# Adjacency stage of a graph network: GpSimd takes one of VectorE's products, SP the release of TensorE, ScalarE the stores

## The chip, the cores and the metric

One Trainium2 chip, one core. The metric is the device time of one execution of the whole kernel in microseconds (us); the median of three runs stands for a kernel.

## The reference

Four graph layers run one behind the other on 3125 nodes with 16 features and 100000 edges. Only the third, a graph convolution in four layers, concerns the change. Cut to what matters:

```python
src = concat([edge_index[0], arange(n)])
dst = concat([edge_index[1], arange(n)])
w = concat([edge_attr, full((n,), 2.0)])
deg = segment_sum(w, dst)
norm = rsqrt(deg)[src] * w * rsqrt(deg)[dst]
for w_i, b_i in layers:
    h = x @ w_i
    x = segment_sum(norm[:, None] * h[src], dst) + b_i
```

The sum over edges is the same linear map in all four layers. The kernel therefore writes it out once as a dense matrix of edge weights, node by node, and multiplies by it four times.

## The kernel before

The kernel is a row of stages, each a block in which the five engines run programs of their own and meet by semaphores; a stage ends when all its engines have ended. The function `adjacency` (L576) is the stage that fills the dense matrix. It lies between 4,904 and 5,474 us of the profiled execution.

Edges lie in slots, 128 to a tile, sorted by the block of 128 nodes at either end. There are 1408 tiles, worked off in 176 batches of 8. For a batch VectorE makes, with 128 slots on the partitions and 8 x 128 columns (1,024 elements in a partition, bf16):

- `now` (L640): the batch's five fields, copied out of the list,
- `near` (L642): a one-hot of one end, by comparing the field with a row of column numbers,
- `hot` (L643): a one-hot of the other end, in the same way,
- `heavy` (L646): three products of `near` with the edge weight's three bf16 parts, k = 0, 1, 2, which together carry the float32 weight.

All are double-buffered: before batch n VectorE waits that TensorE has done batch n-2 (`done`). The wait on `near_s` ahead of the products is for its own `near`. The last product raises `hot_s`.

TensorE multiplies `hot` by the three `heavy` of each tile, 24 matmuls in a batch, and adds into a window of PSUM whose place it loads from a table (L694). It waits for `hot_s`, and for each tile for `freed`, which GpSimd raises: GpSimd only loads another table (L678) and waits until ScalarE has emptied the bank that the tile writes to (`evac`, L682 and L683). ScalarE goes through 25 strips of 7 banks; when the last tile of a bank is in (`done`), it copies the bank to `whole` (L664), and then zeros over the bank (L666). SP stores each `whole` to `near` in HBM (L605). The matrix is read back by the next stages.

The loops of VectorE, TensorE and GpSimd go through `batches`, which unrolls the first and last batches and loops over the others two at a time.

Of the kernel before, what the change touches and what calls it, by code (L numbers as in the profile page):

```python
# [5 lines left out]
ALU = mybir.AluOpType  # L6
# [7 lines left out]
P = 128  # L14
N, E, D = 3125, 100000, 16
NB = -(-N // P)
# [17 lines left out]
COUNTED = "the tables are counted on chip from node indices and cut to the last block"  # L34
# [9 lines left out]
BT = 8  # L44
NT2 = -(-(E // P + NB * NB) // (2 * BT)) * 2 * BT
SLOTS2 = NT2 * P
WIDTH_SLOTS = 32
GROUPS = -(-NB // 4)
# [527 lines left out]
def adjacency(nc, m):  # L576

    total = NT2 // BT
    with ExitStack() as ctx:
        sb, ps, sem = makers(nc, ctx, "adj")  # L580
        rec, fld = sb("rec", [P, NT2, 2]), sb("fld", [P, 5, NT2], BF16)
        rest = sb("rest", [P, NT2])
        iota, zeros = sb("iota", [P, P, 2], BF16), sb("zeros", [P, 512])
        now = sb("now", [P, 2, 5, BT], BF16)
        hot, near = sb("hot", [P, 2, BT // 2, P, 2], BF16), sb("near", [P, 2, BT // 2, P, 2], BF16)
        heavy = sb("heavy", [P, 2, 3, BT // 2, P, 2], BF16)
        whole = sb("whole", [P, GROUPS, 512])
        table, marks = sb("table", [1, 2, NT2], I32), sb("marks", [1, NB, 8], I32)
        tables_in = sem("tables_in")
        sums = ps("sums", [P, 8 * 512])  # L590
        names = ("rec_in", "step", "now_s", "near_s", "hot_s", "done", "evac", "copied", "cleared", "freed")
        rec_in, step, now_s, near_s, hot_s, done, evac, copied, cleared, freed = map(sem, names)
        saved = [sem(f"saved{k}") for k in range(GROUPS)]
        block = ctx.enter_context(nc.Block())

        @block.sync
        def _(sp):
            sp.dma_start(rec[:, :, :], m.slots2[0:SLOTS2, :].rearrange("(q t) k -> q t k", q=P)).then_inc(rec_in, 16)
            sp.dma_start(table[:, :, :].rearrange("o k t -> o (k t)"), m.table_dram.rearrange("k t -> (k t)")[None, :]).then_inc(tables_in, 16)
            sp.dma_start(marks[:, :, :].rearrange("o s k -> o (s k)"), m.marks_dram[None, :]).then_inc(tables_in, 16)  # L600

            def store(s):
                for k in range(GROUPS):
                    sp.wait_ge(copied, GROUPS * s + k + 1)
                    sp.dma_start(m.near[bass.ds(s, 1), :, k * 512:(k + 1) * 512].rearrange("o q c -> q (o c)"),  # L605
                                 whole[:, k, :]).then_inc(saved[k], 16)

            store(0)
            with sp.Fori(0, NB - 1) as i:
                store(i + 1)  # L610
            for k in range(GROUPS):
                sp.wait_ge(saved[k], 16 * NB)

        @block.vector
        def _(dve):
            nc.vector.memset(zeros[:, :], 0.0).then_inc(cleared, 1)
            nc.vector.tensor_copy(iota[:, :, :], m.iota_row[:, :, None].to_broadcast([P, P, 2]))
            dve.wait_ge(rec_in, 16)
            ends = rec[:, :, :].bitcast(BF16)
            w = rec[:, :, 1]  # L620
            nc.vector.tensor_copy(fld[:, 0, :], ends[:, :, 0])
            nc.vector.tensor_copy(fld[:, 1, :], ends[:, :, 1])
            nc.vector.tensor_copy(fld[:, 2, :], w).then_inc(step, 1)
            dve.wait_ge(step, 1)
            nc.vector.tensor_tensor(rest[:, :], w, fld[:, 2, :], ALU.subtract).then_inc(step, 1)
            dve.wait_ge(step, 2)
            nc.vector.tensor_copy(fld[:, 3, :], rest[:, :]).then_inc(step, 1)
            dve.wait_ge(step, 3)
            nc.vector.tensor_tensor(fld[:, 4, :], rest[:, :], fld[:, 3, :], ALU.subtract).then_inc(step, 1)
            dve.wait_ge(step, 4)  # L630
            wide = [P, BT // 2, P, 2]
            columns = iota[:, None, :, :].to_broadcast(wide)

            def spread(h, k):
                return now[:, h, k, :].rearrange("q (a t) -> q a t", t=2)[:, :, None, :].to_broadcast(wide)

            def turn(q, h):
                n = 2 * q + h
                wait(dve, done, (n - 1) * BT)
                nc.vector.tensor_copy(now[:, h, :, :], fld[:, :, bass.ds(n * BT, BT)]).then_inc(now_s, 1)  # L640
                dve.wait_ge(now_s, n + 1)
                nc.vector.tensor_tensor(near[:, h], spread(h, 1), columns, ALU.is_equal).then_inc(near_s, 1)  # L642
                nc.vector.tensor_tensor(hot[:, h], spread(h, 0), columns, ALU.is_equal)  # L643
                dve.wait_ge(near_s, n + 1)
                for k in range(3):
                    last = nc.vector.tensor_tensor(heavy[:, h, k], spread(h, 2 + k), near[:, h], ALU.mult)  # L646
                last.then_inc(hot_s, 1)

            batches(dve, total, 3, 1, turn)

        @block.scalar
        def _(act):
            act.wait_ge(cleared, 1)
            act.wait_ge(tables_in, 32)

            def strip(s):
                _, until = nc.values_load_multi_w_load_instructions(marks[0:1, bass.ds(s, 1), :].rearrange("o s k -> o (s k)"),
                                                                    engines=[mybir.EngineType.Activation], min_val=0, max_val=NT2,
                                                                    skip_runtime_bounds_check_because=COUNTED)
                for k in range(GROUPS):  # L660
                    act.wait_ge(done, until[k] & 2047)
                    if not isinstance(s, int):
                        act.wait_ge(saved[k], 16 * s)
                    nc.scalar.copy(whole[:, k, :], sums[:, k * 512:(k + 1) * 512]).then_inc(copied, 1)  # L664
                    act.wait_ge(copied, GROUPS * s + k + 1)
                    nc.scalar.copy(sums[:, k * 512:(k + 1) * 512], zeros[:, :]).then_inc(evac, 1 if k < GROUPS - 1 else 2)  # L666

            strip(0)
            with act.Fori(0, NB - 1) as i:
                strip(i + 1)  # L670

        @block.gpsimd
        def _(pool):
            pool.wait_ge(tables_in, 32)

            def turn(q, h):
                n = 2 * q + h
                _, cleared_by = nc.values_load_multi_w_load_instructions(  # L678
                    table[0:1, 1, bass.ds(n * BT, BT)], engines=[mybir.EngineType.Pool], min_val=0,
                    max_val=(NB - 1) * (WIDTH_SLOTS + 1), skip_runtime_bounds_check_because=COUNTED)  # L680
                for j in range(BT):
                    pool.wait_ge(evac, cleared_by[j] & 511)  # L682
                    pool.sem_inc(freed, 1)  # L683

            batches(pool, total, 1, 1, turn)

        @block.tensor
        def _(pe):
            clear(nc, m, sums[:, :]).then_inc(evac, 8)
            pe.wait_ge(tables_in, 32)  # L690

            def turn(q, h):
                n = 2 * q + h
                _, at = nc.values_load_multi_w_load_instructions(  # L694
                    table[0:1, 0, bass.ds(n * BT, BT)], engines=[mybir.EngineType.PE], min_val=0,
                    max_val=(WIDTH_SLOTS - 1) * P, skip_runtime_bounds_check_because=COUNTED)
                pe.wait_ge(hot_s, n + 1)
                for j in range(BT):
                    pe.wait_ge(freed, n * BT + j + 1)
                    for k in range(3):  # L700
                        last = nc.tensor.matmul(sums[:, bass.ds(at[j], P)], hot[:, h, j // 2, :, j % 2], heavy[:, h, k, j // 2, :, j % 2], start=False,  # L701
                                                stop=True, skip_group_check=True)
                    last.then_inc(done, 1)

            batches(pe, total, 1, 1, turn)
# [487 lines left out]
def batches(eng, total, first, last, body):  # L1193

    assert (total - first - last) % 2 == 0 and first % 2 == 1
    for n in range(first):
        body(n // 2, n % 2)
    with eng.Fori(0, (total - first - last) // 2) as i:
        body(i + first // 2, 1)
        body(i + first // 2 + 1, 0)  # L1200
    for n in range(total - last, total):
        body(n // 2, n % 2)
# [1155 lines left out]
```

## Time and profile before

| | us |
|---|---|
| median of 3 runs (7813.29 to 7814.69) | 7814.04 |
| the profiled execution's own time | 7800.33 |
| its span in the trace | 7798.6 |
| stretch with this stage's batches | 4904.7 to 5473.4 |
| VectorE busy over the span | 5828.1 (75%) |
| TensorE matmuls busy over the span | 5672.4 (73%) |
| GpSimd busy over the span | 4339.3 (56%) |
| ScalarE busy over the span | 1632.8 (21%) |

PE is TensorE's matmul, PEld its weight load, DVE VectorE, ACT ScalarE, POOL GpSimd, SP SyncE. A q behind the name is the engine's sequencer, which loads registers, waits, and issues DMAs; that is not counted as busy. L with a number is a line of the kernel. The granted clock is TensorE's, as a share of 2.4 GHz.

### The profile page before, as it was taken

The numbers are of one execution on the slowest core, as the hardware profiler recorded it, in microseconds if no ns is written. First come the engines' busy times: TensorE is split into PE (matmuls) and PEld (weight loads), VectorE is DVE, ScalarE is ACT, GpSimd is POOL, SyncE is SP. The second block draws the span as 40 slices with busy tenths as digits, with TensorE's granted clock in tenths as the row PEclk, the third lists the DMA queues.
The fourth block names the chain that finished last, engine by engine and source line by source line (L and its number), as shares of the span: only waits on it lengthen the run. The fifth ranks groups of instructions, "written<-read, shape, count | busy, mean of one in ns | idle before, by whom it ended". The sixth has DMA issues, their size and how long they took to land. (4 is left out here: it accounts for less than half of the span.)

```text
span 7798.6 us, 120454 instructions
## 1 busy us (share of the span) xinstructions
PE 5672.4 (73%) x33569; PEld 3858.9 (49%) x33570; DVE 5828.1 (75%) x11466; ACT 1632.8 (21%) x2705; POOL 4339.3 (56%) x4159
## 2 busy tenths in 40 slices
PE   5444445644446888886999996555497899999999
PEld 4333334544444555554555553344243566666555
DVE  8666664943335999998999998999100688888998
ACT  1111110110002555552222222341000222222000
POOL 3777777777775777774777776000000677776000
PEclk7555555555557999998999998999798555555999
DMA  4222223311112333333111111220655111111000
GB/s 138 62 65 64 62 64 92 98 40 37 37 36 56 85 83 84 84 83 46 43 44 43 44 43 27 93 110 39 226 195 228 31 32 32 32 32 27 0 0 1
DMA packets 488640, 514.24 MB, mean 66 GB/s; under 512 B 250662, under 2 KB 393904, under 8 KB 478457
## 3 DMA queue, kind: packets, MB, share of 16 engines
q1 hardware_dynamic: 345050, 446.67, 18.1%
q0 software_dynamic: 132160, 43.32, 5.3%
q10 hardware_dynamic: 11232, 21.73, 0.9%
q8 instruction: 110, 1.80, 0.1%
q14 instruction: 88, 0.72, 0.0%
HBM read 415.04 MB, written 96.23 MB: 66 GB/s over the span
## 5 line engine op out<-in xcount | busy, mean ns | idle before, releaser
L1241 POOL DMA_INDIRECT sh_ring<-node,sh_idx x832 | 853.9, 1026 | 1502.5 <-DVE sh_idx L1965 1244.5
L1490 POOL DMA_INDIRECT slots<-sm_rec,sm_row x832 | 899.4, 1081 | 383.1 <-issue 211.6
L1317 POOL DMA_INDIRECT mx_ring<-node,mx_idx x832 | 862.1, 1036 | 319.2 <-issue 222.8
L892 POOL DMA_INDIRECT mid_ring<-typed,mid_idx x832 | 870.3, 1046 | 258.9 <-issue 253.3
L570 POOL DMA_INDIRECT slots<-rank_staged,rank_row_i x800 | 826.6, 1033 | 284.4 <-issue 262.1
L520 PE MATMUL rank_found<-rank_next_sb,rank_hot_hi_t 25*125 25x128 f32 x1600 | 374.3, 422 | 613.3 <-ACT rank_next_sb L498 610.0
L1600 PE MATMUL sm_sums<-sm_both,sm_hot 128*128 128x512 f32 x1664 | 787.8, 596 | 0.4 <-DVE sm_both L1521 0.2
L1097 PE MATMUL mid_sums<-mid_ring,mid_hot_d 128*128 128x17 f32 x1664 | 391.7, 375 | 449.6 <-DMA mid_ring<-typed,mid_idx 437.2
L520 PEld LDWEIGHTS rank_found<-rank_next_sb,rank_hot_hi_t 25*125 25x125 f32 x1600 | 347.4, 323 | 639.0 <-issue 632.4
L1097 PEld LDWEIGHTS mid_sums<-mid_ring,mid_hot_d 128*128 128x128 f32 x1664 | 383.3, 312 | 466.3 <-issue 466.3
L2205 PE MATMUL srl_sums<-srl_outer,srl_hot_lo 128*128 128x400 f32 x1664 | 561.4, 501 | 7.4 <-DVE srl_outer L2187 7.4
L1340 DVE TENSOR_TENSOR_SCAN mx_run<-mx_far,mx_run,mx_logit 128x512 f32<-128x512 f32 x414 | 508.9, 1270 | 21.5
L701 PE MATMUL adj_sums<-adj_heavy,adj_hot 128*128 128x128 bf16 x4224 | 321.9, 222 | 245.0 <-DVE adj_heavy L646 129.4
L1421 PE MATMUL mx_best<-mx_run_e,mx_hot 128*128 128x256 f32 x1664 | 418.8, 395 | 70.0 <-DVE top L1328 39.3
L1558 ACT ACTIVATE sm_both<-sm_net_a 128x512 f32<-128x512 f32 x416 | 248.4, 597 | 939.2 <-PE sm_net_a L1587 939.2
L2205 PEld LDWEIGHTS srl_sums<-srl_outer,srl_hot_lo 128*128 128x128 f32 x1664 | 317.3, 191 | 252.4 <-DVE srl_outer L2187 9.1
L2105 PE MATMUL sh_hid_ps<-sh_ends_t,mlp 32*128 32x512 f32 x416 | 392.8, 1096 | 51.7 <-ACT sh_ends_t L2058 51.7
L701 PEld LDWEIGHTS adj_sums<-adj_heavy,adj_hot 128*128 128x128 bf16 x4224 | 245.0, 98 | 323.3 <-issue 276.4
L1751 DVE TENSOR_TENSOR agg<-c_sums,dinv_row 128x3200 f32<-128x3200 f32 x4 | 14.0, 3491 | 502.7 <-PEq L1790 502.7
L1010 DVE COPY mid_ring<-fields 128x8 f32<-128x8 f32 x104 | 18.8, 181 | 495.6 <-PE mid_sums L1099 495.6
L1600 PEld LDWEIGHTS sm_sums<-sm_both,sm_hot 128*128 128x128 f32 x1664 | 283.5, 190 | 209.9 <-issue 200.8
L1421 PEld LDWEIGHTS mx_best<-mx_run_e,mx_hot 128*128 128x128 f32 x1664 | 302.6, 192 | 152.1 <-ACT mx_run_e L1371 114.6
(427 smaller groups left out, 12580.2 us busy)
## 6 DMA issues: line engine op xcount, KB each, us to landing
strips<-near SPq DMA_DIRECT2D x76, 1600.0 KB, 10.6
mx_far<-far_row SPq DMA_DIRECT2D x208, 256.0 KB
rank_key_row<-key_rows SPq DMA_DIRECT2D x100, 488.3 KB
near<-adj_whole SPq DMA_DIRECT2D x175, 256.0 KB, 2.0
sm_low<-low_row SPq DMA_DIRECT2D x208, 128.0 KB
sh_low<-low_row SPq DMA_DIRECT2D x104, 256.0 KB, 3.3
feat_t<-mid_out ACTq DMA_DIRECT2D x104, 204.0 KB
mx_feat<-feat_t SPq DMA_DIRECT2D x208, 102.0 KB
```

Of the source, the lines that this page charges most:

```text
L520: last = nc.tensor.matmul(found[h][:, j, :], hot_hi_t[:, h, j, :], next_sb[:, h, j * P:(j + 1) * P], start=True, stop=True, skip_group_che ...
L570: pool.indirect_dma_start(m.slots, bass.IndirectOffsetOnAxis(ap=row_i[:, h, j:j + 1], axis=0), staged[:, h, j, :], None).then_inc(sent[h], 16)
L701: last = nc.tensor.matmul(sums[:, bass.ds(at[j], P)], hot[:, h, j // 2, :, j % 2], heavy[:, h, k, j // 2, :, j % 2], start=False, stop=Tru ...
L892: pool.indirect_dma_start(ring[:, n % DEEP, j, 0:D], None, m.typed, bass.IndirectOffsetOnAxis(ap=idx[:, t:t + 1], axis=0)).then_inc(gather ...
L1097: nc.tensor.matmul(sums[:, bass.ds(blocks[j // 2] * K17, K17)], hot_d[:, h, j, :], ring[:, n % DEEP, j, 0:K17], start=False, stop=True, sk ...
L1241: pool.indirect_dma_start(ring[:, h, j, :], None, table, bass.IndirectOffsetOnAxis(ap=idx[:, h, j:j + 1], axis=0)).then_inc(part, 16)
L1317: pool.indirect_dma_start(ring[:, n % DEEP, j, :], None, m.node40, bass.IndirectOffsetOnAxis(ap=idx[:, t:t + 1], axis=0)).then_inc(gathere ...
L1340: last = nc.vector.tensor_tensor_scan(run[:, h, c, :], far[:, h, :], logit[:, c, :], before, ALU.add, ALU.max)
L1421: last = nc.tensor.matmul(best[:, k, :], hot[:, h, 2 * k + j, :], run_e[:, h, 2 * k + j, :], start=j == 0, stop=j == 1, skip_group_check=True)
L1490: pool.indirect_dma_start(m.slots2, bass.IndirectOffsetOnAxis(ap=row2[:, t:t + 1], axis=0), rec2[:, t, :], None).then_inc(ordered, 16)
L1600: last = nc.tensor.matmul(sums[r % 2][:, :], hot[:, h, 2 * (r % 2) + j, :], both[:, r % 2, j].rearrange("q a c -> q (a c)"), start=j == 0, ...
L2205: last = nc.tensor.matmul(sums[:, 0:NB * D], hot_lo[:, h, j, :], outer[:, h, j, :], start=False, stop=True, skip_group_check=True)
```

## The change

- The third product (k = 2) leaves VectorE. GpSimd makes it, from the same `now` and `near`, when `near_s` says that `near` is there, and raises a new semaphore `third_s`, for which TensorE waits besides `hot_s`.
- SP takes over the loop that raises `freed`, with its table load.
- ScalarE issues the stores, each behind the second copy of its bank, and waits at the end until they have landed.

```diff
         @block.sync
-            def store(s):
-                for k in range(GROUPS):
-                    sp.wait_ge(copied, GROUPS * s + k + 1)
-                    sp.dma_start(m.near[bass.ds(s, 1), :, k * 512:(k + 1) * 512].rearrange("o q c -> q (o c)"),
-                                 whole[:, k, :]).then_inc(saved[k], 16)
...
+            sp.wait_ge(tables_in, 32)
+
+            def turn(q, h):
+                n = 2 * q + h
+                _, cleared_by = nc.values_load_multi_w_load_instructions(
+                    table[0:1, 1, bass.ds(n * BT, BT)], engines=[mybir.EngineType.SP], min_val=0,
+                    max_val=(NB - 1) * (WIDTH_SLOTS + 1), skip_runtime_bounds_check_because=COUNTED)
+                for j in range(BT):
+                    sp.wait_ge(evac, cleared_by[j] & 511)
+                    sp.sem_inc(freed, 1)
+
+            batches(sp, total, 1, 1, turn)
         @block.vector
-                for k in range(3):
+                for k in range(2):
                     last = nc.vector.tensor_tensor(heavy[:, h, k], spread(h, 2 + k), near[:, h], ALU.mult)
                 last.then_inc(hot_s, 1)
         @block.scalar
                     nc.scalar.copy(sums[:, k * 512:(k + 1) * 512], zeros[:, :]).then_inc(evac, 1 if k < GROUPS - 1 else 2)
+                    act.dma_start(m.near[s:s + 1, :, k * 512:(k + 1) * 512].rearrange("o q c -> q (o c)") if isinstance(s, int) else
+                                  m.near[bass.ds(s, 1), :, k * 512:(k + 1) * 512].rearrange("o q c -> q (o c)"),
+                                  whole[:, k, :]).then_inc(saved[k], 16)
...
+            for k in range(GROUPS):
+                act.wait_ge(saved[k], 16 * NB)
         @block.gpsimd
-            pool.wait_ge(tables_in, 32)
+            wide = [P, BT // 2, P, 2]
 
             def turn(q, h):
                 n = 2 * q + h
-                _, cleared_by = nc.values_load_multi_w_load_instructions(
...
-                for j in range(BT):
-                    pool.wait_ge(evac, cleared_by[j] & 511)
-                    pool.sem_inc(freed, 1)
-
-            batches(pool, total, 1, 1, turn)
+                pool.wait_ge(near_s, n + 1)
+                third = now[:, h, 4, :].rearrange("q (a t) -> q a t", t=2)[:, :, None, :].to_broadcast(wide)
+                nc.gpsimd.tensor_tensor(heavy[:, h, 2], third, near[:, h], ALU.mult).then_inc(third_s, 1)
+
+            batches(pool, total, 3, 1, turn)
         @block.tensor
                 pe.wait_ge(hot_s, n + 1)
+                pe.wait_ge(third_s, n + 1)
```

On VectorE, one batch of the loop before (a table of column numbers is `adj_iota`, the list of fields `adj_fld`):

```order
L640 COPY adj_now<-adj_fld 128x40
L641 REGISTER_ALU
L642 TENSOR_TENSOR adj_near<-adj_now,adj_iota 128x1024
L643 TENSOR_TENSOR adj_hot<-adj_now,adj_iota 128x1024
L646 TENSOR_TENSOR adj_heavy<-adj_now,adj_near 128x1024 x3
```

and now:

```order
L641 COPY adj_now<-adj_fld 128x40
L642 REGISTER_ALU
L643 TENSOR_TENSOR adj_near<-adj_now,adj_iota 128x1024
L644 TENSOR_TENSOR adj_hot<-adj_now,adj_iota 128x1024
L647 TENSOR_TENSOR adj_heavy<-adj_now,adj_near 128x1024 x2
```

One of five large operations in a batch has left VectorE; the order of the others stands. On GpSimd, the stage's loop over two batches before (`adj_table` holds the banks' counts):

```order
L1198 ISA
L678 REGISTER_ALU
L678 TENSOR_LOAD adj_table
L682 REGISTER_ALU x8
L678 ISA
L678 TENSOR_LOAD adj_table
L682 REGISTER_ALU x8
L1198 REGISTER_ALU
L1198 COMPARE_AND_BRANCH
```

and now, with the three batches ahead of the loop and the one behind it:

```order
L686 TENSOR_TENSOR adj_heavy<-adj_now,adj_near 128x1024 x3
L1202 UNCONDITIONAL_BRANCH
L1202 ISA
L686 TENSOR_TENSOR adj_heavy<-adj_now,adj_near 128x1024
L684 ISA
L686 TENSOR_TENSOR adj_heavy<-adj_now,adj_near 128x1024
L1202 REGISTER_ALU
L1202 COMPARE_AND_BRANCH
L686 TENSOR_TENSOR adj_heavy<-adj_now,adj_near 128x1024
```

GpSimd had only register work in this stage and now has one product of 1,024 elements in each batch; its table load and register work stand on SP instead.

## Rows read from the trace of the kernel before

**Rows 1.** The page, block 1: busy us, share of the span, instructions.

```profile
PE 5672.4 (73%) x33569; PEld 3858.9 (49%) x33570; DVE 5828.1 (75%) x11466; ACT 1632.8 (21%) x2705; POOL 4339.3 (56%) x4159
```

**Rows 2.** Windows: length, busy PE, PEld, DVE, ACT, POOL, granted clock, DMA share, GB/s.

```profile
4880.00:4904.00 24.00, 12.27 (x15) 4.95 (x16) 17.02 (x10) 0.00 (x0) 0.00 (x0) 0.50 0.17 61
...
5000.00:5100.00 100.00, 56.70 (x747) 42.98 (x744) 98.94 (x188) 47.48 (x83) 0.00 (x0) 1.00 0.28 110
```

**Rows 3.** Groups by line, 4904 to 5474: busy us, mean ns, idle before, releaser.

```profile
L646 DVE TENSOR_TENSOR adj_heavy<-adj_now,adj_near 128x1024 bf16<-128x1024 bf16 x528 | 332.1, 683 | 0.0
L701 PE MATMUL adj_sums<-adj_heavy,adj_hot 128*128 128x128 bf16 x4224 | 321.9, 222 | 245.0 <-DVE adj_heavy L646 129.4 <-POOLq L683 115.6
...
L642 DVE TENSOR_TENSOR adj_near<-adj_now,adj_iota 128x1024 bf16<-128x1024 bf16 x176 | 121.7, 692 | 6.0
L643 DVE TENSOR_TENSOR adj_hot<-adj_now,adj_iota 128x1024 bf16<-128x1024 bf16 x176 | 120.4, 684 | 0.0
```

**Rows 4.** Timeline, one batch: start us, us, engine, line, operation.

```profile
5403.32 0.16 DVE L640 COPY adj_now<-adj_fld 128x40 bf16 x1
...
5403.62 1.80 PE L701 MATMUL adj_sums<-adj_heavy,adj_hot 128*128 128x128 bf16 x24 [1.36 <-DVE adj_heavy L646]
5404.13 0.69 DVE L643 TENSOR_TENSOR adj_hot<-adj_now,adj_iota 128x1024 bf16<-128x1024 bf16 x1
5404.73 1.89 DVE L646 TENSOR_TENSOR adj_heavy<-adj_now,adj_near 128x1024 bf16<-128x1024 bf16 x3
5406.54 0.17 DVE L640 COPY adj_now<-adj_fld 128x40 bf16 x1
```

**Rows 5.** The tile `now`: ns shortest/median/longest, first and last start.

```profile
L640 DVE COPY adj_now<-adj_fld x176: 161/164/173, 4904.7 to 5467.7; 128x40 bf16 x172, 128x40 bf16<-128x40 bf16 x4
```

**Rows 6.** Timeline of the kernel's first stage, 20.4 to 24.

```profile
20.49 0.85 POOL L214 CAST fr_typ_f<-fr_typ_i 125x800 f32<-125x800 int32 x1
20.72 1.17 DVE L246 TENSOR_TENSOR fr_hot_lo<-fr_lo,fr_iota 125x1024 bf16<-125x1024 bf16 x1 [0.33 <-PE fr_by_dst L342]
...
21.43 2.60 POOL L216 TENSOR_TENSOR edges<-edges,fr_typ_f 125x800 f32<-125x800 f32 x1
21.81 2.33 DVE L246 TENSOR_TENSOR fr_hot_hi<-fr_hi,fr_iota 125x200 bf16<-125x200 bf16 x1
```

**Rows 7.** The same line, L246, from 24.5 to 100 us.

```profile
L246 DVE TENSOR_TENSOR fr_hot_lo<-fr_lo,fr_iota x88: 680/692/693, 24.1 to 99.6; 125x1024 bf16<-125x1024 bf16 x88
L246 DVE TENSOR_TENSOR fr_hot_hi<-fr_hi,fr_iota x87: 250/254/257, 24.7 to 99.3; 125x200 bf16<-125x200 bf16 x87
```

**Rows 8.** GpSimd's groups by line and shape, whole span.

```profile
L206 POOL MEMSET ht<- 17x3200 f32 x1 | 2.8, 2754 | 0.0
...
L207 POOL MEMSET edges<- 125x800 f32 x1 | 2.1, 2084 | 0.0
...
L214 POOL CAST fr_typ_f<-fr_typ_i 125x800 f32<-125x800 int32 x1 | 0.8, 849 | 0.1
```

**Rows 9.** Timeline of the first stage, just ahead of rows 6.

```profile
16.42 4.01 POOL L212 TENSOR_SCALAR edges<-fr_src_i 125x800 f32<-125x800 int32 x1
...
18.75 0.69 DVE L246 TENSOR_TENSOR fr_hot_lo<-fr_lo,fr_iota 125x1024 bf16<-125x1024 bf16 x1 [0.35 <-DVE fr_lo L240]
```

**Rows 10.** Timeline, TensorE's first two batches in the stage.

```profile
4908.18 2.74 PE L701 MATMUL adj_sums<-adj_heavy,adj_hot 128*128 128x128 bf16 x24 [2.46 <-POOLq L683]
...
4911.48 1.87 PE L701 MATMUL adj_sums<-adj_heavy,adj_hot 128*128 128x128 bf16 x24 [0.57 <-DVE adj_heavy L646]
```

**Rows 11.** Sequencers: GpSimd's table load; a store that ScalarE issues elsewhere (L909).

```profile
L678 POOLq TENSOR_LOAD <-adj_table x176: 562/568/942, 4898.6 to 5411.8; - x176
...
L909 ACTq DMA_DIRECT2D feat_t<-mid_out x104: 277/277/579, 1461.6 to 2378.5; - x104
```

**Rows 12.** Timeline, the last bank of the stage.

```profile
5473.34 0.59 ACT L666 COPY adj_sums<-adj_zeros 128x512 f32<-128x512 f32 x1
5473.41 0.33 SPq L605 DMA_DIRECT2D near<-adj_whole  x1
```

More of the change, by code:

```diff
@@ L590, in adjacency @@
         sums = ps("sums", [P, 8 * 512])
-        names = ("rec_in", "step", "now_s", "near_s", "hot_s", "done", "evac", "copied", "cleared", "freed")
-        rec_in, step, now_s, near_s, hot_s, done, evac, copied, cleared, freed = map(sem, names)
+        names = ("rec_in", "step", "now_s", "near_s", "hot_s", "done", "evac", "copied", "cleared", "freed", "third_s")
+        rec_in, step, now_s, near_s, hot_s, done, evac, copied, cleared, freed, third_s = map(sem, names)
         saved = [sem(f"saved{k}") for k in range(GROUPS)]
@@ L600, in _ @@
             sp.dma_start(marks[:, :, :].rearrange("o s k -> o (s k)"), m.marks_dram[None, :]).then_inc(tables_in, 16)
-            def store(s):
-                for k in range(GROUPS):
-                    sp.wait_ge(copied, GROUPS * s + k + 1)
-                    sp.dma_start(m.near[bass.ds(s, 1), :, k * 512:(k + 1) * 512].rearrange("o q c -> q (o c)"),
-                                 whole[:, k, :]).then_inc(saved[k], 16)
[L608 to L612, printed above, removed]
+            sp.wait_ge(tables_in, 32)
[8 more added lines that the diff above has]
+            batches(sp, total, 1, 1, turn)
         @block.vector
@@ L670, in _ @@
                 strip(i + 1)
+            for k in range(GROUPS):
+                act.wait_ge(saved[k], 16 * NB)
         @block.gpsimd
         def _(pool):
-            pool.wait_ge(tables_in, 32)
+            wide = [P, BT // 2, P, 2]
             def turn(q, h):
                 n = 2 * q + h
-                _, cleared_by = nc.values_load_multi_w_load_instructions(
-                    table[0:1, 1, bass.ds(n * BT, BT)], engines=[mybir.EngineType.Pool], min_val=0,
-                    max_val=(NB - 1) * (WIDTH_SLOTS + 1), skip_runtime_bounds_check_because=COUNTED)
-                for j in range(BT):
-                    pool.wait_ge(evac, cleared_by[j] & 511)
-                    pool.sem_inc(freed, 1)
-            batches(pool, total, 1, 1, turn)
+                pool.wait_ge(near_s, n + 1)
+                third = now[:, h, 4, :].rearrange("q (a t) -> q a t", t=2)[:, :, None, :].to_broadcast(wide)
+                nc.gpsimd.tensor_tensor(heavy[:, h, 2], third, near[:, h], ALU.mult).then_inc(third_s, 1)
+            batches(pool, total, 3, 1, turn)
         @block.tensor
```

## The prediction

> **What bounds the kernel now.** I read the page's busy times first, then windows inside the stage that the change touches, then the groups of that stage, its timeline, and at last the one place in the whole trace where GpSimd and VectorE both do arithmetic at the same time.
>
> No engine is busy through the whole span [rows 1]; the stages have different limits, so the change is priced in its own stage. There VectorE is busy 98.94 us of 100, matmuls 56.70, ScalarE 47.48, GpSimd nothing, with the granted clock at 1.00 [rows 2]. VectorE's groups are three products of 683 ns, and the two one-hots of 692 and 684 ns, with no idle time to speak of, while TensorE stands idle for 245.0 us of the stage [rows 3]. So VectorE sets the pace. The pace itself is best taken from starts, since neighbouring operations overlap a little: 176 copies of `now` start between 4904.7 and 5467.7 us, so a batch takes 563.0 / 175 = 3.217 us [rows 5]. One batch on the timeline goes 5403.32 to 5406.54 us, and its three products run from 5404.73 to 5406.54, 1.81 us or 0.603 us each [rows 4]. TensorE's 24 matmuls take 1.80 us of it and then wait [rows 4].
>
> **The change, part by part.**
>
> *One product leaves VectorE.* 0.603 us in each of 176 batches: 106 us off the engine that sets the pace, if nothing comes in its place. VectorE's own work would then be 3.217 - 0.603 = 2.614 us in a batch.
>
> *GpSimd makes that product.* The stage before shows no arithmetic on GpSimd, so two things are open: how long the product takes, and whether VectorE can work beside it. Rows 6 and 7 speak on the second. VectorE's small comparison of 125 x 200 bf16, two SBUF operands, takes 254 ns in the 87 undisturbed cases [rows 7]. The one that was issued while GpSimd did its only elementwise operation with two SBUF inputs (2.60 us for 125 x 800, ended at 21.43 + 2.60 = 24.03 us) took 2.33 us and ended at 21.81 + 2.33 = 24.14 us, right after it [rows 6]. It was held for 2.33 - 0.254 = 2.076 us. The larger comparison just before, beside a GpSimd cast of 0.85 us, took 1.17 in place of 0.692 us [rows 6, 7]. All four large operations that stay on VectorE are of this very kind, bf16 with two operands in SBUF [rows 3]. I therefore take it that VectorE stands while GpSimd makes the product.
>
> One row speaks the other way: another comparison ran in its usual 0.69 us from 18.75 us on, although GpSimd's one-input operation of 16.42 to 20.43 us was then on record as running [rows 9]. The Trainium skill (SBUF — State Buffer, Who interferes with whom) says that a VectorE instruction with two SBUF inputs and a GpSimd instruction that reads SBUF exclude each other for a whole instruction; by that rule the stage gets longer, and rows 6 agree with it (2.33 us), the row of 0.69 us does not. By that row the stage would get shorter by the 106 us above. I side with rows 6, because there GpSimd's operation has two inputs as here.
>
> If they exclude each other, it does not matter who wins the interface. If GpSimd gets it behind `hot`, the first product waits; if VectorE keeps it, it runs at most two batches ahead, stands at its wait for `done`, and GpSimd works off its products then. Either way a batch costs 2.614 us of VectorE plus the time H for which GpSimd holds it.
>
> *How long is H?* Bounds from both sides. High: 2.076 us for 800 elements [rows 6, 7] is 2.595 ns each, for 1,024 elements 2.657 us. That operation wrote one field of records of 24 floats, and a memset into such fields costs 2084 / 800 = 2.6 ns an element where one into adjoining elements costs 2754 / 3200 = 0.86 [rows 8], so its writes may have set its time. Low: a cast of 800 adjoining elements with one input takes 849 ns, 1.06 ns each [rows 8], for 1,024 elements 1.087 us. The product has two inputs and adjoining output, so I take the cast's rate once for each input: 2 x 1.087 = 2.17 us. It lies between the ends, nearer to the high one.
>
> The Trainium skill (GPSIMD Engine Reference, 3.1 Elementwise — side-by-side cycle accounting) gives 4497 ns for such an operation on 2,048 float32 elements. Half of that, an estimate, is 2.25 us for 1,024, and the sum below would be +290 in place of +276 us. No row here has a bf16 product on GpSimd.
>
> A batch is then 2.614 + 2.17 = 4.78 us, 1.567 us more than now; times 176, **+276 us**. With the low end +85 us, with the high end +361 us. The gain turns into a loss as soon as H is over the 0.603 us that VectorE saves, and even the low end is.
>
> *TensorE waits for `third_s` too.* If GpSimd gets the interface behind `hot`, the product is there before VectorE's last; the wait costs nothing. TensorE's batch of 1.80 us leaves it idle longer, so its clock may fall to the lower level of 1.2 GHz, which the window ahead of the stage shows (0.50) [rows 2]. The first batch, in which it rose, took 2.74 us, and the next began 0.57 us later [rows 10]: 3.31 us at most, under 4.78. Nothing.
>
> *SP raises `freed`.* A table load of 0.568 us in a batch, and eight small steps. GpSimd's last load was at 5411.8 us, VectorE's last batch at 5467.7 us [rows 5, 11]: the releases run up to 56 us ahead, so even a slower SP is hidden, in a batch that gets longer. That TensorE's waits name that release for 115.6 us [rows 3] is no limit, as VectorE has no idle time. Nothing.
>
> *ScalarE issues the stores.* A store issued there elsewhere costs its sequencer 0.277 us [rows 11]; 175 of them, 48 us, lie beside ScalarE's 47.48 busy us of 100 [rows 2], in a stage that gets longer. The store now stands behind the second copy, so only the last one shows: it left at 5473.41 us, and now leaves when the copy of 5473.34 + 0.59 us is done [rows 12], +0.5 us. SP's own queue loses 175 stores, which nobody waited for.
>
> Sum: +276 + 0.5 = **+277 us**, some 3.5%. On the profiled execution (7800.33 us) that is 8077; its median of runs lies 13.7 us higher, 7814.04, so I predict **8091 us**.
>
> **The rivals.** Two per mille, 16 us, is about what a measurement of this kernel tells from no change.
>
> 1. *Faster: the two engines do not meet.* If GpSimd's product runs beside VectorE as in rows 9, VectorE's batch is 2.614 us, TensorE's about 1.80 + 0.57 = 2.37 [rows 4, 10], GpSimd's 2.17. Then -106 us, 7708 us. It decides wherever the excess that one GpSimd product puts on VectorE stays under 0.603 us. Against it: the 2.076 us that the comparison was held [rows 6, 7]. Chance 0.08.
> 2. *No change: they do not meet, and GpSimd is the limit.* An H of about 3.2 us, 3.1 ns an element, would put the pace of now onto GpSimd: 7814 us. It asks for both a slow product and no exclusion. 0.04.
> 3. *Slower by little: they share, access by access.* VectorE is then held only for part of the product, for instance as long as a one-input operation: the low end, +85, 7899 us. For it: the cast beside the comparison held that for 0.48 of its 0.85 us [rows 6, 7]. 0.08.
> 4. *Slower by much: GpSimd reads the weight badly.* The weight's part is read in pieces of two bf16, repeated. If such pieces cost GpSimd what single fields cost its writes, 2.6 ns an element, on top of 1.06 for `near`, H is 3.75 us, a batch 6.36 us, +554, 8368 us. Against it: rows 8 tell of writes only. 0.12.
>
> That leaves 0.68 for the forecast, with an H between some 1.7 and 2.66 us.
>
> **The numbers.** Faster 0.08, same 0.04, slower 0.68 + 0.08 + 0.12 = 0.88. The range goes from 7900 (where rival 3 stands) up to 8260 (an H of 3.1 us, above the high bound of 8175 and some way into rival 4); rivals 1 and 2 and the most of rival 4 are left out, about 0.2.
>
> **What the profile after would show.** Right: in the adjacency stage a batch of 4.8 us between copies of `now`; one VectorE operation in each batch, most likely the first product behind `hot`, that takes about 2.8 us in place of 0.683 and ends with GpSimd's; TensorE idle for longer, with waits on VectorE; all other stages of their old length. Wrong: VectorE's operations all at 683 to 692 ns (rival 1 or 2, told apart by whether GpSimd has idle time), or a GpSimd product of 1 us (rival 3), or near 4 us (rival 4); or a batch paced by `freed` or by ScalarE's stores, which I cost at nothing.

## The result, and the profile after

The changed kernel takes 8008.43 us (median; 8003.37 to 8028.24), the kernel before 7813.66 us beside it: a ratio of 1.0253, 95% interval 1.0241 to 1.0265. That is 194.8 us slower; 277 us were forecast.

The page's first block, to be read against [rows 1]:

```profile
PE 5767.4 (72%) x33569; PEld 3964.1 (50%) x33570; DVE 6023.9 (75%) x11290; ACT 1637.5 (20%) x2705; POOL 4744.8 (59%) x4334
```

VectorE has 176 instructions fewer than before, and is busy 195.8 us longer, about as much as the loss. GpSimd has 405 us more.

The tile `now` in the kernel after, its lines by ns shortest/median/longest, then first and last start ([rows 5] before):

```profile
L647 DVE TENSOR_TENSOR adj_heavy<-adj_now,adj_near x352: 676/1529/2384, 4913.3 to 5670.3; 128x1024 bf16<-128x1024 bf16 x176
L641 DVE COPY adj_now<-adj_fld x176: 157/160/174, 4911.9 to 5666.6; 128x40 bf16 x172, 128x40 bf16<-128x40 bf16 x4
L643 DVE TENSOR_TENSOR adj_near<-adj_now,adj_iota x176: 691/691/693, 4912.1 to 5666.8; 128x1024 bf16<-128x1024 bf16 x176
L644 DVE TENSOR_TENSOR adj_hot<-adj_now,adj_iota x176: 682/685/687, 4912.7 to 5667.4; 128x1024 bf16<-128x1024 bf16 x176
L686 POOL TENSOR_TENSOR adj_heavy<-adj_now,adj_near x176: 2271/2276/2278, 4912.9 to 5667.6; 128x1024 bf16<-128x1024 bf16 x176
```

A batch is now (5666.6 - 4911.9) / 175 = 4.313 us, 1.096 us over the 3.217 of before; times 176, 193 us. What lies ahead of the stage and what lies behind it have kept their lengths to within 8 us. The one-hots are as fast as ever. The products are not: two kinds hide behind the median of 1529 ns, as the shortest, 676, and the longest, 2384 ns, show.

The timeline of one batch after:

```profile
5201.03 0.69 DVE L643 TENSOR_TENSOR adj_near<-adj_now,adj_iota 128x1024 bf16<-128x1024 bf16 x1
...
5201.64 0.69 DVE L644 TENSOR_TENSOR adj_hot<-adj_now,adj_iota 128x1024 bf16<-128x1024 bf16 x1
5201.80 2.28 POOL L686 TENSOR_TENSOR adj_heavy<-adj_now,adj_near 128x1024 bf16<-128x1024 bf16 x1 [2.04 <-DVE adj_near L643]
5202.24 2.38 DVE L647 TENSOR_TENSOR adj_heavy<-adj_now,adj_near 128x1024 bf16<-128x1024 bf16 x1
...
5205.15 0.16 DVE L641 COPY adj_now<-adj_fld 128x40 bf16 x1
```

GpSimd starts beside `hot` and ends at 5204.08. VectorE's first product, issued at 5202.24, ends at 5204.62, 0.54 us behind that, so nearly all of its own work comes after. It is the picture of [rows 6].

A window of 100 us of the same kernel ([rows 2] before; length, busy PE, PEld, DVE, ACT, POOL, granted clock, DMA share, GB/s):

```profile
5200.00:5300.00 100.00, 53.63 (x552) 45.00 (x552) 99.20 (x117) 37.64 (x64) 52.35 (x23) 0.71 0.22 84
```

VectorE is still busy all the time, though it does less: the profile counts the time in which an operation is held as busy. TensorE has the same matmuls in a longer time, and its granted clock fell from 1.00 to 0.71. VectorE does not wait for it: the view of the stage's groups has 0.0 us of idle time before the copies of `now`.

### The profile page after: what moved, and what is told of

The parts are those of the page before. It is cut to its first block and busy times, and to the rows that moved or that the text cites. A ratio compares the mean times of both kernels' runs of the same rounds, so it can differ in the third digit from the quotient of the medians.

```text
span 8004.3 us, 120756 instructions
## 1 busy us (share of the span) xinstructions
PE 5767.4 (72%) x33569; PEld 3964.1 (50%) x33570; DVE 6023.9 (75%) x11290; ACT 1637.5 (20%) x2705; POOL 4744.8 (59%) x4334
## 5 line engine op out<-in xcount | busy, mean ns | idle before, releaser
L705 PE MATMUL adj_sums<-adj_heavy,adj_hot 128*128 128x128 bf16 x4224 | 415.2, 271 | 344.8 <-DVE adj_heavy L647 231.4
L686 POOL TENSOR_TENSOR adj_heavy<-adj_now,adj_near 128x1024 bf16<-128x1024 bf16 x176 | 400.6, 2276 | 423.3 <-DVE adj_near L643 423.3
L705 PEld LDWEIGHTS adj_sums<-adj_heavy,adj_hot 128*128 128x128 bf16 x4224 | 351.1, 122 | 410.3 <-issue 388.1
L647 DVE TENSOR_TENSOR adj_heavy<-adj_now,adj_near 128x1024 bf16<-128x1024 bf16 x352 | 525.1, 1530 | 0.0
```

## The experiments

Three theories were tried. Theory 1: VectorE stands while GpSimd reads the operands of its product. Theory 2: the moved queue work costs the time. Theory 3: TensorE costs it, by its new wait or its lower clock. The 0.0 us above already speak against theory 3. The kernel before was timed again beside each group of these kernels, with medians of 7813.02, 7804.10 and 7800.76 us; so ratios are compared, not times.

**Only the queues move.** All three products stay on VectorE.

```diff
-                for k in range(2):
+                for k in range(3):
...
-            batches(pool, total, 3, 1, turn)
...
-                pe.wait_ge(third_s, n + 1)
```

> Only the queue work moves: SP releases TensorE, ScalarE issues the stores; VectorE makes all three products and GpSimd does nothing in the stage. Theory 1 (the loss is VectorE standing while GpSimd's product holds what they share): VectorE still sets the pace, a batch takes 3.217 us, the time is 7814 us within 16. Theory 2 (the loss comes from the queues: SP raises freed too slowly, or ScalarE's stores hold up the emptying of banks): a good part of the 195 us shows here, batches over 3.4 us, time over 7850 us.

7812.84 us, ratio 1.000 (0.999 to 1.001), a batch of 3.217 us. Theory 2 falls: SP's release and ScalarE's stores cost nothing at this pace.

**Only the product moves.** GpSimd makes it and then raises `freed` as before; SP stores.

```diff
+                pool.wait_ge(near_s, n + 1)
+                nc.gpsimd.tensor_tensor(heavy[:, h, 2], third, near[:, h], ALU.mult).then_inc(third_s, 1)
...
-                for k in range(3):
+                for k in range(2):
...
+                pe.wait_ge(third_s, n + 1)
```

> Only the product moves to GpSimd; GpSimd also keeps raising freed behind it and SP keeps the stores. Theory 1: batch 4.31 us as in the changed kernel, the first product behind hot takes about 2.38 us, time 8008 us within 30. Theory 2: batch near 3.2 us or less, time 7814 us or below.

8009.48 us, ratio 1.0256 (1.0239 to 1.0273), a batch of 4.313 us: the whole change, from one of its three parts.

**Nobody makes the third product.**

```diff
-                nc.gpsimd.tensor_tensor(heavy[:, h, 2], third, near[:, h], ALU.mult).then_inc(third_s, 1)
...
-heavy[:, h, k, j // 2, :, j % 2]
+heavy[:, h, min(k, 1), j // 2, :, j % 2]
```

> As the changed kernel, but nobody makes the third product and TensorE multiplies the second one twice in its place (24 matmuls as before), so the weight's third part is left out of the matrix. Theory 1: VectorE's four operations take 0.69 us each, a batch 2.614 us, time about 7814 - 106 = 7708 us: what the change could have gained without the collision. Theory 3 (TensorE, its extra wait or its lower clock sets the pace): a batch well over 2.7 us, time over 7725 us.

7748.25 us, ratio 0.9921 (0.9904 to 0.9937), a batch of 2.835 us. That misses the 2.614 us of theory 1, and lies where theory 3 was expected (over 2.7 us). But neither thing that theory 3 names is there: this kernel has no third product to wait for, and the granted clock is 1.00. What sets the pace instead is in a window and in the waits of the stage (who waited for whom: us in total, times, longest):

```profile
5000.00:5100.00 100.00, 64.16 (x844) 48.68 (x845) 92.10 (x176) 55.99 (x96) 0.00 (x0) 1.00 0.31 122
```

```profile
PE adj_sums L696 <- SPq L611: 126.9, 124, 1.5
DVE adj_now L641 <- PE adj_sums L696: 27.3, 86, 0.6
```

VectorE is busy 92 us of 100 and now waits for TensorE, and TensorE most often for `freed` (L611). So without a collision the next bound would have been met at once. Where VectorE does not wait, its batch is as expected, from 5104.64 to 5107.26, or 2.62 us; this is what 2.614 us stand for below:

```profile
5104.64 0.17 DVE L641 COPY adj_now<-adj_fld 128x40 bf16 x1 [0.17 <-PE adj_sums L696]
...
5107.26 0.17 DVE L641 COPY adj_now<-adj_fld 128x40 bf16 x1
```

**The same with the old queues.** To tell whether SP is what makes `freed` late:

```diff
 # the kernel before
-                for k in range(3):
+                for k in range(2):
...
-heavy[:, h, k, j // 2, :, j % 2]
+heavy[:, h, min(k, 1), j // 2, :, j % 2]
```

> No third product on any engine (TensorE multiplies the second one twice, the weight's third part is left out), with GpSimd raising freed and SP storing as before the change. In the kernel with the moved queues and no third product a batch took 2.835 us, as VectorE waited for TensorE and TensorE mostly for freed. If SP or ScalarE's stores make freed late: a batch near 2.614 us here, about 7708 us. If it is the emptying of the banks itself, on whichever engine the queues are: 2.83 us again, 7748 us.

7739.63 us, ratio 0.9921 (0.9905 to 0.9938), a batch of 2.831 us. It is not SP: with GpSimd raising `freed` and SP storing the pace is the same. That points to the emptying of the banks, whose copies neither kernel changes; those copies themselves were not made faster here, so this is the likely cause and not a shown one.

**VectorE waits for GpSimd's product.** The two never work at once.

```diff
+                dve.wait_ge(third_s, n + 1)
                 nc.vector.tensor_tensor(hot[:, h], spread(h, 0), columns, ALU.is_equal)
```

> As the changed kernel, but VectorE waits for GpSimd's product behind near, ahead of hot, so the two never work at the same time. It tells what the 2.276 us of GpSimd's product are. If all of it is work, and the first 0.5 us of it ran beside hot: product 2.28 us, a batch 2.614 + 2.28 + some 0.2 us of hand-over = 5.1 us, time about 8145 us. If 0.5 us of it was waiting for hot to end: product 1.75 us, a batch about 4.55 us, time about 8050 us. In both cases VectorE's four operations take 0.69 us each.

8076.62 us, ratio 1.034 (1.0319 to 1.0361), a batch of 4.711 us. One batch on its timeline:

```profile
5203.40 0.69 DVE L643 TENSOR_TENSOR adj_near<-adj_now,adj_iota 128x1024 bf16<-128x1024 bf16 x1
...
5204.18 1.89 POOL L687 TENSOR_TENSOR adj_heavy<-adj_now,adj_near 128x1024 bf16<-128x1024 bf16 x1 [2.82 <-DVE adj_near L643]
...
5206.10 0.69 DVE L645 TENSOR_TENSOR adj_hot<-adj_now,adj_iota 128x1024 bf16<-128x1024 bf16 x1 [2.00 <-POOL adj_heavy L687]
```

The product alone takes 1.89 us, between the two values expected. In the changed kernel VectorE is held for 4.313 - 2.614 = 1.70 us. So by these differences some 0.19 us of the product, at its start or end, hold nobody, and 2.28 - 1.89 = 0.39 us of its span there were a wait for `hot`: most of the product did not run beside `hot`.

**GpSimd writes and reads nothing.** A memset takes the product's place. A semaphore step of GpSimd stands between its wait and the operation, here and in the next.

```diff
-                nc.gpsimd.tensor_tensor(heavy[:, h, 2], third, near[:, h], ALU.mult).then_inc(third_s, 1)
+                pool.sem_inc(m.pool_passed, 1)
+                nc.gpsimd.memset(heavy[:, h, 2], 0.0).then_inc(third_s, 1)
```

> As the changed kernel, but GpSimd clears the third product's tile by a memset of the same 128 x 1,024 bf16 in place of the product: it writes and reads nothing, so the weight's third part is left out of the matrix. Theory 1 as reads alone (VectorE is held only while GpSimd reads SBUF): VectorE's operations stay at 0.69 us, the time is that of the kernel without a third product, 7748 us. Theory 1 as any use of SBUF by GpSimd: about 0.86 ns an element, 0.88 us, are added to VectorE's 2.614 us, a batch 3.5 us, time about 7860 us.

7762.78 us, ratio 0.9947 (0.9930 to 0.9963). The tile's lines:

```profile
L647 DVE TENSOR_TENSOR adj_heavy<-adj_now,adj_near x352: 683/685/689, 4917.6 to 5434.3; 128x1024 bf16<-128x1024 bf16 x176
L686 POOL MEMSET adj_heavy<- x176: 951/951/952, 4917.2 to 5433.3; 128x1024 bf16 x176
```

The longest of 352 products is 689 ns beside 0.95 us of GpSimd writing in every batch. The memset's writes do not hold these operations. A batch is 2.949 us, 0.11 more than without the memset, and VectorE waits for TensorE for it. TensorE's waits name `freed` most (139.4 us, 122 times); why it comes later than without the memset stays open.

**GpSimd reads one operand.**

```diff
-                nc.gpsimd.tensor_tensor(heavy[:, h, 2], third, near[:, h], ALU.mult).then_inc(third_s, 1)
+                pool.sem_inc(m.pool_passed, 1)
+                nc.gpsimd.tensor_copy(heavy[:, h, 2], near[:, h]).then_inc(third_s, 1)
```

> As the changed kernel, but GpSimd copies near into the third product's tile: one input in place of two, the weight's third part is replaced by the one-hot itself in the matrix. Theory 1 (held while GpSimd reads): 1.0 us by the cast's rate, a little less of it outside hot, so VectorE held for 0.8 to 1.1 us, a batch 3.4 to 3.7 us, time 7850 to 7900 us. If only an operation with two inputs holds VectorE (the row of 0.69 us beside a one-input operation): 7748 us.

7852.73 us, ratio 1.0063 (1.0047 to 1.0080), a batch of 3.455 us. The first product of a batch on its timeline:

```profile
5202.17 1.52 DVE L647 TENSOR_TENSOR adj_heavy<-adj_now,adj_near 128x1024 bf16<-128x1024 bf16 x1
```

VectorE is held for 3.455 - 2.614 = 0.84 us, half of what two operands cost. The idea that only a GpSimd operation with two inputs holds it falls.

**GpSimd makes half of the product.**

```diff
-                third = now[:, h, 4, :].rearrange("q (a t) -> q a t", t=2)[:, :, None, :].to_broadcast(wide)
-                nc.gpsimd.tensor_tensor(heavy[:, h, 2], third, near[:, h], ALU.mult).then_inc(third_s, 1)
+                third = now[:, h, 4, :].rearrange("q (a t) -> q a t", t=2)[:, 0:2, None, :].to_broadcast([P, 2, P, 2])
+                nc.gpsimd.tensor_tensor(heavy[:, h, 2, 0:2], third, near[:, h, 0:2], ALU.mult).then_inc(third_s, 1)
```

(VectorE makes the other half, `[:, 2:4]`.)

> As the changed kernel, but GpSimd makes only the first half of the third product (4 of 8 tiles, 512 elements) and VectorE the other half. Theory 1 with a hold in proportion to the elements (1.70 us for 1,024): VectorE 2.614 + about 0.34 us of its own, held for 0.85, a batch 3.80 us, time about 7917 us. With a fixed part of several tenths of a us in each hold: over 7940 us. If small pieces fit into VectorE's gaps: under 7850 us.

7911.18 us, ratio 1.0137 (1.0120 to 1.0153), a batch of 3.796 us: 3.80 was expected. VectorE's own half:

```profile
5202.99 0.41 DVE L648 TENSOR_TENSOR adj_heavy<-adj_now,adj_near 128x512 bf16<-128x512 bf16 x1
5203.32 0.16 DVE L641 COPY adj_now<-adj_fld 128x40 bf16 x1
```

From start to start it takes 0.33 us, which leaves a hold of 3.796 - 2.614 - 0.33 = 0.85 us. Three kernels thus give one price: 1.70 us for 2 x 1,024 elements read, 0.84 for 1,024, 0.85 for 2 x 512, always 0.82 to 0.83 ns for an element read.

**GpSimd starts later.** Its product waits for VectorE's two and meets the next batch.

```diff
-                pool.wait_ge(near_s, n + 1)
+                pool.wait_ge(hot_s, n + 1)
```

> As the changed kernel, but GpSimd's product waits for VectorE's two products of the same batch in place of near, so that it meets the copy and near of the next batch. Theory 1 (the sum of both engines' time, whoever comes first): near takes about 2.39 in place of 0.69 us, the products 0.68 us, a batch 4.3 us, time 8008 us within 30. If the place matters (the copy is not held and covers part of the product): a batch 4.1 us, time about 7970 us.

7997.55 us, ratio 1.0252 (1.0236 to 1.0268), a batch of 4.318 us. Its timeline:

```profile
5201.47 1.89 POOL L686 TENSOR_TENSOR adj_heavy<-adj_now,adj_near 128x1024 bf16<-128x1024 bf16 x1 [2.43 <-DVE adj_heavy L647]
5201.57 2.33 DVE L643 TENSOR_TENSOR adj_near<-adj_now,adj_iota 128x1024 bf16<-128x1024 bf16 x1
...
5210.11 1.89 POOL L686 TENSOR_TENSOR adj_heavy<-adj_now,adj_near 128x1024 bf16<-128x1024 bf16 x1 [2.43 <-DVE adj_heavy L647]
5210.95 0.17 DVE L641 COPY adj_now<-adj_fld 128x40 bf16 x1 [0.92 <-PE adj_sums L705]
```

Now `near` is held, and the batch is as long. The two engines read different halves of the double buffers here, so it is not that both want the same data. The sum is made up in another way, though: in 117 of the batches the copy first waits for TensorE (85.0 us in all), as in the second one shown, and `near` is held for less (its median is 1768 ns). The copy, which has one operand, is not held: it takes its usual 0.17 us though GpSimd is 0.84 us into its product. What that saves is not gained, since GpSimd's product now begins only when VectorE's are done. So the place made no difference to the time here, but in part, it seems, because two effects cancel.

**A version that relieves VectorE in another way.** The kernel before, with the three products as one operation.

```diff
-                for k in range(3):
-                    last = nc.vector.tensor_tensor(heavy[:, h, k], spread(h, 2 + k), near[:, h], ALU.mult)
-                last.then_inc(hot_s, 1)
+                nc.vector.tensor_tensor(heavy[:, h].rearrange("q k a c t -> q k (a c t)"),
+                                        now[:, h, 2:5, :].rearrange("q k (a t) -> q (k a) t", t=2)[:, :, None, :].to_broadcast([P, 3 * BT // 2, P, 2]),
+                                        near[:, h].rearrange("q a c t -> q (a c t)")[:, None, :].to_broadcast([P, 3, BT * P]),
+                                        ALU.mult).then_inc(hot_s, 1)
```

> The kernel before, with VectorE's three products written as one operation over 3 x 1,024 elements. If its time per element stays what starts on the timeline show (0.603 us for 1,024, of which some 0.07 us seems fixed), two fixed parts are saved, a batch 3.217 - 0.14 = 3.08 us, time about 7814 - 24 = 7790 us. If the larger access pattern costs VectorE its rate, an operation of over 2 us and a time over 7830 us.

7780.62 us, ratio 0.9975 (0.9965 to 0.9985), a batch of 3.081 us. The three products together:

```profile
L645 DVE TENSOR_TENSOR adj_heavy<-adj_now,adj_near 128x3072 bf16<-128x3072 bf16 x176 | 308.3, 1752 | 0.0
```

1.752 us, against the 1.89 us of three in a row in [rows 4]. The gain is small, but its interval lies below 1, and the changed kernel stands at 1.0253.

**The one-hots as one operation too**, on top of that:

```diff
-                nc.vector.tensor_tensor(near[:, h], spread(h, 1), columns, ALU.is_equal).then_inc(near_s, 1)
-                nc.vector.tensor_tensor(hot[:, h], spread(h, 0), columns, ALU.is_equal)
+                two = [P, BT, P, 2]
+                nc.vector.tensor_tensor(both[:, h].rearrange("q e a c t -> q (e a) c t"),
+                                        now[:, h, 0:2, :].rearrange("q e (a t) -> q (e a) t", t=2)[:, :, None, :].to_broadcast(two),
+                                        iota[:, None, :, :].to_broadcast(two), ALU.is_equal).then_inc(near_s, 1)
```

> As the one before, and the two one-hots also as one operation over 2 x 1,024 elements. It saves another 0.07 us, but the products then wait for the operation right ahead of them, which near had not to do since hot stood between: 0.1 us or so lost. So within 0.1 us of a batch of the one before, time 7775 to 7805 us.

7787.91 us, ratio 0.9983 (0.9974 to 0.9992), a batch of 3.136 us. It gives nothing more. As was expected, the products now wait for the operation right ahead of them: on the timeline they start 1.26 us behind its start, while in the kernel with the products alone joined they start 1.21 us behind `near`.

## Why the prediction was right, and where its size was off

- *VectorE sets the pace, and a product taken away saves 0.603 us.* Right: where nobody makes the third product and VectorE does not wait, its batch takes 2.62 us.
- *VectorE stands while GpSimd's product reads.* Right, and shown by the product alone (ratio 1.0256), the memset (no hold), the copy (half the hold) and the half product. The rule of the Trainium skill (SBUF — State Buffer, Who interferes with whom), that such a VectorE operation collides with a GpSimd instruction that reads and not with one that only writes, agrees with both: 2384 ns beside the product, 685 ns beside the memset. Of the whole instruction that the prediction named, 1.70 of the 1.89 us were held, and the measurement decides.
- *It does not matter who wins.* Not shown: in the batches above GpSimd's product always went ahead of VectorE's next large operation. What the runs show is that its place did not change the sum, 4.313 us with the start behind `near` and 4.318 us with the start behind the products.
- *H = 2.17 us.* This term was off: 1.70 us. The step that failed is "the cast's rate once for each input". The cast's 849 ns [rows 8] were taken as 1.06 ns an element. With 0.83 ns for each element read, its 800 elements would be 0.66 us, and the other 0.19 us would be a part that holds nobody, as the 0.19 us between 1.89 and 1.70 us above. So a rate taken from one short operation seems to have had a fixed part in it; this fits the numbers, but no run took the cast apart. 1.70 - 0.603 = 1.096 us in 176 batches is 193 us in place of 276. The high bound of 2.657 us, from an operation on scattered fields, was too high by more.
- The estimate of 2.25 us from the Trainium skill (GPSIMD Engine Reference, 3.1 Elementwise — side-by-side cycle accounting) lies near the 2.276 us on record after the change, but only by the wait for `hot` in that record; alone the product takes 1.89 us, and the measurement decides.
- *TensorE's clock and its wait cost nothing.* Right: its clock fell to 0.71 in the mean, and a batch's 24 matmuls took 2.74 us where it was 0.50 (5205.40 to 5208.20), the time of [rows 10], which 4.313 us hide.
- *SP's release and ScalarE's stores cost nothing.* Right: ratio 1.000.
- *The rival "faster", 7708 us.* Its price was wrong, too: without any third product the kernel came to a ratio of 0.9921, not 0.9865. I had looked at TensorE's matmuls as the next bound, and took the waits on `freed` for harmless because GpSimd was 56 us ahead at the end of the stage. At the end hardly a bank is left to be emptied (in the kernel before, ScalarE is busy for 1.17 us from 5400 to 5474); in the middle `freed` comes late, and a batch stays at 2.83 us where VectorE needs 2.61.
- *The row of 0.69 us [rows 9]* spoke against the collision. I set it aside because GpSimd's operation there has one input, and that reason was wrong: in [rows 6] the cast, with one input, had held a comparison for 0.48 us, and the copy of one operand here holds VectorE for 0.84 us. A GpSimd operation whose reads are over while its scattered writes go on would explain the row, but that operation was not tried again, and the row stays open.

## What to carry to other kernels

Here an operation with two operands in SBUF, moved from a busy VectorE to GpSimd, did not run beside what was left there, which has two operands in SBUF as well: the price was what GpSimd reads, 1.70 us against the 0.60 us saved, in both places tried. A place in the old trace where both engines do arithmetic at once can tell this before anything is built, though one of the rows there spoke the other way. And where an engine sets the pace, joining its operations can give a little of what moving them was meant to give (0.9975).

## What was not expected of the hardware

The hold goes by elements that GpSimd reads, 0.82 to 0.83 ns each, in the three kernels measured (bf16, one operand or two, 512 or 1,024 elements), with no fixed part that could be seen. It is no general figure: the float32 operation of [rows 6], which reads 1,600 elements, half of them scattered, held VectorE for 2.076 us or more, at least 1.3 ns each. A held VectorE operation is counted as busy, so its busy share (99.20 of 100 us) looks like work.
